# Another order of three PSUM banks for the eight up tiles of a feed-forward network

## The diff under test

The pattern of banks is another. The instructions and their order on each engine stay the same.

```diff
-HID = (0, 1, 0, 2, 1, 0, 2, 1)
+HID = (0, 1, 2, 0, 1, 2, 0, 1)
```

## The program it belongs to

```python
for l in range(3):
    si = x @ attn_w[l, :d]
    sj = x @ attn_w[l, d:]
    scores = leaky_relu(si[:, :, None] + sj[:, None, :] + attn_b[l])
    attn = softmax(where(mask, scores, -inf))
    h = layernorm(x + attn @ x, g1[l], beta1[l])
    ff = gelu(h @ W1[l] + b1[l]) @ W2[l] + b2[l]      # 256 -> 1024 -> 256
    x = layernorm(h + ff, g2[l], beta2[l])
```

## The kernel as it stood

| | us |
|---|---|
| time, median of 3 runs | 1777.63 (1772.39 to 1778.48) |
| the profiled execution, time | 1772.73 |
| the profiled execution, span | 1770.9 |
| TensorE (PE) busy | 1634.6 (92%) |
| VectorE (DVE) busy | 1503.6 (85%) |
| ScalarE (ACT) busy | 1274.1 (72%) |
| first up tile, last up tile | 44 and 1288 |

### Profiler output for the unedited kernel

How to read it: one execution, slowest core, us unless ns; L and a number is a source line. 1 busy time by engine, 2 the same in 40 slices (tenths; PEclk the granted TensorE clock), 3 DMA queues, 4 the chain that set the end, 5 groups by cost and what they waited for, 6 DMA issues and landing times.

```text
span 1770.9 us, 34718 instructions
## 1 busy us (share of the span) xinstructions
PE 1634.6 (92%) x10748; PEld 1183.3 (67%) x10748; DVE 1503.6 (85%) x4607; ACT 1274.1 (72%) x2753; POOL 928.7 (52%) x650
## 2 busy tenths in 40 slices
PE   3999999999999999999999999997888999999995
PEld 3677666767777777777766666665566776767773
DVE  5788888889888898889988989898878888888872
ACT  3888887777777877777777777785656767667664
POOL 3356655554455544555466565675364544445432
PEclk9999999999999999999999999998989999999998
DMA  8210100010000000000100000000100101010101
GB/s 290 77 36 19 37 24 12 0 36 0 0 0 0 0 0 0 0 0 0 44 14 25 25 13 25 13 25 12 37 13 1 37 19 37 19 36 19 31 25 36
DMA packets 49750, 45.90 MB, mean 26 GB/s; under 512 B 2432, under 2 KB 48176, under 8 KB 49648
## 3 DMA queue, kind: packets, MB, share of 16 engines
q1 hardware_dynamic: 48384, 41.87, 7.7%
q0 software_dynamic: 400, 1.97, 0.3%
q10 hardware_dynamic: 864, 0.81, 0.2%
HBM read 36.25 MB, written 8.39 MB: 25 GB/s over the span
## 4 chain that ended last, share of the span: by engine, by line
PE 52%; ACT 18%; DVE 16%; issue 7%; POOL 5%; DVEq 1%; DMA 0%; ACTq 0%; POOLq 0%
PE bank L1004 18%; PE bank L1017 16%; DVE junk L1338 4%; PE bank L1078 3%; PE bank L1112 3%; ACT bank L744 3%; ACT gt L742 3%; PE bank L964 2%; DVE z L1382 2%; PE bank L1068 2%; ACT z L727 2%; DVE gt L1407 2%; POOL xin L614 2%; PE bank L992 2%; PE bank L1088 2%
## 5 line engine op out<-in xcount | busy, mean ns | idle before, releaser
L1017 PE MATMUL bank<-w2h,gt 128*128 (+1 forms) x3072 | 568.6, 274 | 0.0
L1004 PE MATMUL bank<-ht,w1h 128*128 128x512 f16 x1536 | 461.3, 382 | 41.4 <-DVE gt L1407 40.5
L742 ACT ACTIVATE gt<-bank,b1c 128x512 f16<-128x512 f32 x384 | 263.5, 686 | 238.7 <-PE bank L1004 237.9
L1017 PE MATMUL bank<-w2l,gt 128*128 (+1 forms) x1536 | 420.3, 274 | 0.0
L1017 PEld LDWEIGHTS bank<-w2h,gt 128*128 128x128 f16 x3072 | 302.3, 98 | 55.6 <-issue 0.3
L1407 DVE TENSOR_TENSOR gt<-bank,gt 128x512 f16<-128x512 f32 x384 | 259.5, 685 | 92.0 <-ACT bank L744 91.6
L476 POOL TENSOR_TENSOR rstd<-ve,half 128x4 f32<-128x4 f32 x96 | 97.8, 1018 | 394.0 <-DVE ve L1372 309.1
L1004 PE MATMUL bank<-ht,w1l 128*128 128x512 f16 x768 | 293.7, 382 | 0.0
L744 ACT ACTIVATE bank<-bank,b1c 128x512 f32<-128x512 f32 x384 | 252.8, 658 | 0.0
L1004 PEld LDWEIGHTS bank<-ht,w1h 128*128 (+1 forms) x1536 | 146.8, 98 | 154.2 <-DVE gt L1407 35.1
L1017 PEld LDWEIGHTS bank<-w2l,gt 128*128 128x128 f16 x1536 | 150.9, 98 | 43.6 <-issue 0.3
(11 more groups left out here) (201 smaller groups left out, 3406.6 us busy)
## 6 DMA issues: line engine op xcount, KB each, us to landing
xs<-in_x SPq DMA_DIRECT2D x16, 512.0 KB, 4.4
xin<-in_x SPq DMA_DIRECT2D x16, 512.0 KB, 4.0
out<-xin SPq DMA_DIRECT2D x16, 512.0 KB, 3.2
adji<-in_adj SPq DMA_DIRECT2D x28, 256.0 KB, 3.7
xin<-in_L_gnn_W SPq DMA_DIRECT2D x8, 512.0 KB, 4.0
gt<-in_L_gnn_W SPq DMA_DIRECT2D x2, 1024.0 KB, 10.9
z<-in_adj SPq DMA_DIRECT2D x4, 256.0 KB, 10.4
aw<-in_L_gnn_attn_w ACTq DMA_DIRECT2D x1, 512.0 KB, 7.8
```

Source lines behind the costliest of these rows:

```text
L742: eng.activation(gt[:, 0, m, :], hid[HID[m]][:, :], ACT.Gelu, scale=1.0 / WS, bias=b1c[:, l, m:m + 1]).then_inc(gh_done, 1)
L1004: ins = eng.matmul(hid[HID[m]][:, :], w[:, l, k, m * 128:(m + 1) * 128], ht[own][:, a, k, :], start=(n == 0), stop=(n == 3 * KD - 1))
L1017: ins = eng.matmul(pair(ff, g), gt[:, a, k, g * N:(g + 1) * N], w[:, l, k, :], start=(k == 0 and a == 0 and w is w2h and g % 2 == 0), stop ...
```

## Expected

Up to 900 us TensorE and, almost as tightly, a VectorE-ScalarE loop were taken to bound the kernel; in the last layer they stop each other in turn. Terms -10, -3 and +1.5, about -12 us, gave 1766 us, range 1754 to 1777.

## On the chip

The edit hardly moved the run time (+0.37%).

| | before | after |
|---|---|---|
| time, median of 14 runs each, us | 1776.78 (1770.50 to 1779.03) | 1781.71 (1779.92 to 1784.80) |
| ratio to before, 95% interval | 1 | 1.0037 (1.0027 to 1.0047) |
| profiled execution, time / span, us | 1772.73 / 1770.9 | 1782.91 / 1781.1 |

The change makes the kernel slower by 0.37%. The profiled execution of before was one of its quick ones, so the two spans differ by 10.2 us and the medians by 4.9 us. There is one trace of each, so a difference of a few us in one stretch can be chance, unless it repeats from step to step. The granted clock of TensorE is 1.00 in both traces from 47 to 892 us and 0.97 in both from 892 to 1290 us, so it does not make the difference there.

A forecast was written before the change was run, and what follows sets the result against it.

The forecast's parts named there:

- The steady stretch: Up to 900 us: tile 2 waits only 0.29 us or less, over 28 steps; removing this gains 1 to 3 us.
- The last layer: Ten tile 2 waits on L1407, 19 us, nearly all vanish; 8 to 11 us kept, VectorE next limit.
- Tile 0's new wait: Tile 0 waits for tile 6's pass: free in the steady stretch, 1 to 2 us lost near the end.
- The other side: VectorE and ScalarE set the pace, no gain; tile 0 waits 0.2 us in many steps: 1783 us; slower, chance 0.04.

## Afterwards

### Why the prediction was wrong

**The cause.** The change is 0.37% slower because it lets up tile 2 start earlier in the steady stretch (the steps up to about 900 us), and through its gelu and a ScalarE pass this starts GpSimd's mask addition (L541) 0.26 to 0.57 us ahead of VectorE's `drop` instead of 0.00 to 0.29 us behind it. `drop` (L1394) makes the 4 numbers per partition that the next norm on ScalarE waits for. Beside the mask addition it lasts 0.61 to 0.92 us instead of 0.15, on a chain through VectorE and ScalarE that had hardly any slack; the step grows from 24.66 to 25.22 us, 13.6 us from step 0 to 34. With a semaphore wait that orders the mask addition behind `drop` in the changed kernel, that stretch fell from 858.37 to 843.20 us, and the kernel went from 0.37% above the kernel before to 0.33% below it. With up tile 2 alone made to wait as before, the `drop` was at 0.15 us and the step at 24.66 us again. The Trainium skill says in "SBUF — State Buffer", section "Who interferes with whom", that a VectorE instruction with two SBUF inputs contends with a GpSimd instruction that reads SBUF, and that the order of issue decides which of the two blocks. The trace agrees: `drop` has two such inputs, the mask addition started first, at 537.71 us, and `drop` ended at 538.89 us, the mask addition at 538.87.

**The steady stretch: the step that failed.** The prediction said that this stretch would gain 1 to 3 us, and took 3 in its sum. It lost 13.6. The prediction had seen that the loop through VectorE and ScalarE had hardly any slack, and then priced the change only by the wait that it removes, with all durations kept. It did not follow what tile 2 sets off on engines that nobody waited for: gelu, ScalarE pass, mask addition. In the trace of before, `drop` lasted 1.13 us in most steps of the last layer and 2.32 us in one, against 0.15 us in the steady steps; that spread was the sign that its length depends on what runs beside it. A smaller slip beside it: tile 2's waits there were not all 0.29 us or less, five of the 17 were 0.52 to 1.08 us, and together they were 7.0 us. With the mask addition ordered behind `drop` in both kernels, the new banks gain 2.1 us in this stretch (843.20 against 845.30 us), which is in the forecast range.

**The last layer: right in kind, its size not settled.** The prediction said that ten waits of tile 2, 19 us, would nearly all go, that VectorE would be the next limit, and that 8 to 11 us would be kept, before a loss of 1 to 2 us at tile 0. In the traces all ten went and 7.0 us were kept from step 34 to the last up row, with tile 0's new cost in them. The waits of up tiles on `gelu_low` fell from 40.5 to 19.7 us, and 8.6 us came back as waits of down block 0 for VectorE's residual add, which was VectorE's pace.

**The whole, without the collision.** With the mask addition behind `drop` in both kernels, the medians were 1770.80 us on the old banks and 1768.49 us on the new ones: 2.3 us less, where about 12 were forecast. So the collision explains why the kernel became slower, but without it the forecast would still have been several times too large. The two traces have more (2.1 us in the steady stretch and 4.4 from there to the last up row); but the one on the old banks is of an execution of 1776.21 us, so part of that is not the change's.

**Tile 0's new wait: right in place, its size unsure.** The prediction said that up tile 0, which now waits for pass 6 of `gelu_low` (VectorE's subtraction that frees a bank) instead of pass 5, costs nothing in the steady stretch and 1 to 2 us in the last steps. In the changed kernel's steady stretch it waited in four steps, 0.15 to 0.17 us each. With this wait alone, on the old banks, the step stayed at 24.66 us, two of the last steps took 2.8 us more and the whole stretch from step 34 to the last up row 1.1 us more; the time rose by 0.14% (0.00 to 0.28). The prediction had looked at one place, 1227.85 us, where the wait became 6.3 us instead of 5.0; a second one, of 4.5 us, appeared one step earlier, where tile 2 had waited 3.6 us before.

**The other side.** The prediction named the danger of a slower kernel, 1783 us, by tile 0's wait in many steps. The size was about right by luck, for the reason was another: the four short waits of tile 0 make 0.6 of the 13.6 us at most.

**Open.** With tile 2 waiting as before and tile 0's new wait left in, the time was still 0.32% above the kernel before (0.21 to 0.44), of which tile 0's wait explains about half by its own run. Parts of the traces that no change touches, ahead of step 0 and behind the last up row, differ by up to 4.4 us between executions, as much as what is left.

### What to carry to other kernels

Where two engines can block each other, the gain of an earlier start can't be read from waits alone: list what the earlier instruction releases, on every engine, and see which short instruction of the critical chain it now lands on. A short instruction whose length in the trace varies several-fold is the place to look. If the order of the two matters, make it explicit with a semaphore: here one wait that nobody needed for the data turned a loss of 0.37% into a gain of 0.33%. Put the same wait into the kernel before as well, or its own gain is taken for the change's: it was worth 0.20% there.

### What the runs showed of the hardware

VectorE's `drop`, an instruction of 128x4 elements with two SBUF inputs, lasted 0.15 us alone. When GpSimd's mask addition, of 1.16 us and with two SBUF inputs, had started before it, it lasted for what was left of that, 0.23 to 1.15 us over the traces of all six kernels, and ended within 0.03 us of it. In one step of the kernel before it lasted 2.32 us, from 956.84 us to the end of GpSimd's next addition (956.80 to 959.15). Beside `drop` the mask addition kept 1.14 to 1.18 us either way. A start of the mask addition 0.04 us ahead was enough (`drop` 1.13 us); with both starting at 284.97 us `drop` kept 0.15 us and the mask addition took 1.18. The subtraction of `gelu_low`, with one input in PSUM and one in SBUF, kept 0.69 us at most in both kernels while GpSimd was busy.

It also went the other way, with GpSimd as the engine that is held. In the changed kernel with the mask addition ordered behind `drop`, a VectorE instruction with two SBUF inputs, of 2.28 us, had started 0.25 us ahead of the mask addition in the set-up, and the mask addition lasted 3.05 us instead of 1.16, about 1 us beyond the other's end.

```profile
33.87 2.28 DVE L1299 SCALAR_TENSOR_TENSOR w2l<-gt,w2h 128x2048 f16<-128x2048 f32 x1
...
34.12 3.05 POOL L542 TENSOR_TENSOR v<-v,mask 128x512 f32<-128x512 f32 x1 [0.37 <-DVE drop L1395]
```
